# GNN and Mixing layer with routed feed-forward: ScalarE multiplies Mixing's rows by their factors in the feed-forward part

**Profile.** The page is one execution under the profiler, slowest core; times in us unless marked ns, Lnnn a source line. Parts: engine busy times, 40 slices in busy tenths (PEclk is TensorE's granted clock), DMA queues, the critical chain, the costliest instruction groups (busy, mean ns, idle before and its releaser), DMA issues. The chain is left out here.

```text
span 1824.0 us, 24781 instructions
## 1 busy us (share of the span) xinstructions
PE 1498.2 (82%) x5862; PEld 988.7 (54%) x5863; DVE 1514.0 (83%) x2804; ACT 995.5 (55%) x2197; POOL 1079.8 (59%) x960
## 2 busy tenths in 40 slices
PE   5799778888888888888888888888872599899998
PEld 4585345555555555555555555555541366656566
DVE  7573688888888888888888889898985889898977
ACT  2544455566665656565656575747463454455542
POOL 1545637777777777777777777777702673131300
PEclk9896798999999999999999999999996799999999
DMA  9953446667676676767676767676725321111104
GB/s 284 273 164 60 126 132 225 232 230 243 230 236 235 233 238 226 239 228 236 229 238 222 238 228 243 212 249 214 240 107 179 108 85 50 36 35 47 35 1 144
DMA packets 134382, 328.56 MB, mean 180 GB/s; under 512 B 27935, under 2 KB 89023, under 8 KB 127919
## 3 DMA queue, kind: packets, MB, share of 16 engines
q0 software_dynamic: 42384, 121.60, 23.2%
q10 hardware_dynamic: 21038, 125.88, 18.4%
q1 hardware_dynamic: 70896, 80.34, 13.9%
HBM read 193.80 MB, written 133.12 MB: 179 GB/s over the span
## 5 line engine op out<-in xcount | busy, mean ns | idle before, releaser
L1790 POOL DMA_INDIRECT ring<-table_d,src_sb x800 | 882.2, 1103 | 301.5 <-issue 235.5
L2072 PE MATMUL bank<-ring,rS 128*128 128x264 f32 x1600 | 436.4, 415 | 89.8 <-DVE ring L1875 42.0
L2072 PEld LDWEIGHTS bank<-ring,rS 128*128 128x128 f32 x1600 | 303.1, 199 | 235.0 <-issue 158.1
L1973 ACT ACTIVATE ring<-bank 128x264 f32<-128x264 f32 x800 | 301.6, 391 | 176.4 <-PE bank L2072 152.0
L1875 DVE TENSOR_TENSOR ring<-ring,rS 128x1056 f32<-128x1056 f32 x200 | 250.9, 1255 | 1.5 <-ACT rS L1966 1.5
L2547 PE MATMUL bank<-ring,sde 128*128 128x256 f32 x800 | 182.5, 387 | 9.3 <-ACT sde L2486 9.3
L1628 DVE RECIPROCAL r<-r 128x256 f32<-128x256 f32 x104 | 182.0, 1750 | 2.3
L2533 PE MATMUL bank<-sde,ring 128*128 128x512 f32 (+1 forms) x416 | 176.2, 581 | 7.4 <-ACT sde L2486 4.9
L1578 DVE TENSOR_TENSOR r<-r 128x512 f32<-128x512 f32 x169 | 117.0, 692 | 69.6 <-ACT r L1475 29.6
L2547 PEld LDWEIGHTS bank<-ring,sde 128*128 128x128 f32 x800 | 153.7, 194 | 37.6 <-ACT sde L2486 11.5
L1282 PE MATMUL bank<-r,rS 128*128 128x512 f32 x312 | 159.2, 638 | 1.7 <-issue 1.5
(11 more groups left out here) (414 smaller groups left out, 2308.5 us busy)
## 6 DMA issues: line engine op xcount, KB each, us to landing
sums_d<-ring ACTq DMA_DIRECT2D x50, 2176.0 KB, 8.3
rS<-rel_dst_d SPq DMA_DIRECT2D x50, 512.0 KB, 4.0
ring<-table_d,src_sb POOLq DMA_INDIRECT x800
table_d<-sde ACTq DMA_DIRECT2D x13, 544.0 KB, 8.5
sde<-xT SPq DMA_DIRECT2D x13, 512.0 KB, 10.7
r<-x SPq DMA_DIRECT2D x13, 512.0 KB, 10.6
fx_d<-r ACTq DMA_DIRECT2D x13, 512.0 KB, 7.5
rS<-x SPq DMA_DIRECT2D x12, 512.0 KB, 3.6
```

What stands on the lines that cost most here:

```text
L1790: g_.indirect_dma_start(out=rows[:, q, c, :], out_offset=None, in_=L["table_d"], in_offset=bass.IndirectOffsetOnAxis(ap=src_sb[:, t:t + 1] ...
L1973: act(rows[:, q, c, :].rearrange("p (h r) -> p h r", r=ROW)[:, :, 1:ROW], Z[z_of[q * NC + c]].rearrange("p (h r) -> p h r", h=H), ACT.Copy ...
L2072: mm(Z[z_of[n]], S[:, k % 2, e, :], rows[:, q, c, :].rearrange("p (h r) -> p h r", r=ROW)[:, :, 1:ROW], start=True, stop=True)\
```

**Old kernel.**

- time, median of 3 runs (lowest, highest): 1822.91 us (1822.37, 1826.56)
- profiled execution: its own time: 1825.74 us
- profiled execution: span in the trace: 1824.0 us
- busy over the span: PE, DVE, ACT, POOL: 1498.2, 1514.0, 995.5, 1079.8 us
- busy in 1470 to 1500 us: PE, DVE, ACT, POOL: 28.95, 28.67, 14.35, 20.65 us
- busy in 1500 to 1530 us: PE, DVE, ACT, POOL: 26.69, 25.79, 14.66, 15.76 us
- busy in 1530 to 1560 us: PE, DVE, ACT, POOL: 27.61, 28.99, 16.19, 6.24 us
- busy in 1560 to 1590 us: PE, DVE, ACT, POOL: 26.64, 25.64, 15.48, 6.60 us
- busy in 1710 to 1740 us: PE, DVE, ACT, POOL: 30.00, 28.25, 16.83, 10.81 us

**Reference program.**

```python
x = x + gnn(layernorm(x)) + mix(layernorm(x))          # mix returns fx
x = x + ffn(layernorm(x))
...
# end of gnn: division by the softmax sums, residual, layer norm, ELU
out = segment_sum(msgs, dst) + xn
out = (out - mean) / sqrt(var + eps) * gamma + beta
return elu(out)
...
# end of mix: ft is (rows x 256), the factor is one number a row
fx = tanh(norm(ft)) * ft / norm(ft), clipped to norm <= 1 - 1e-5
...
# ffn: the 3124 rows with the best router weight get y
h = gelu(xn2 @ w1 + b1)        # 256 -> 1024
y = (h @ w2 + b2) * weight     # 1024 -> 256
return xn2 + (y where chosen, else 0)
```

**Patch.** The product of `fb` with its factors leaves GpSimd. ScalarE makes it instead, as up to four activations a block (one a tile of 128 x 256, with the factor as `scale`), in the place where `n % 14` is 2. GpSimd's sum waits for it.

```diff
             def rest(b):
 
+                m = len(tiles(b))
+                rest_ready.wait(g, b, 1)
                 xf_in.wait(g, b, 2)
-                m = len(tiles(b))
-                f_of = sc[:, 6, BLK * b:BLK * b + m].unsqueeze(2).to_broadcast([P, m, D])
-                g.tensor_tensor(fb[:, 0:m, :], fb[:, 0:m, :], f_of, ALU.mult).then_inc(rest_ready.sem, 1)
-                rest_ready.wait(g, b, 1)
                 g.tensor_tensor(fb[:, 0:m, :], fb[:, 0:m, :], xf[:, 0:m, :], ALU.add).then_inc(rest_ready.sem, 1)
...
             gathers(0)
             gathers(1)
-            g.wait_ge(f_ready, 1)
             rest(0)
...
+            def scale_fx(b):
+                xf_in.wait(s, b, 2)
+                for j in tiles(b):
+                    ins = act(fb[:, j, :], fb[:, j, :], ACT.Copy, scale=sc[:, 6, BLK * b + j:BLK * b + j + 1])
+                ins.then_inc(rest_ready.sem, 1)
+
...
                     if b < NFB and at == 0:
                         root(b, 1)
+                    elif b < NFB and at == 2:
+                        scale_fx(b)
                     elif b < NFB and at == 4:
                         exp(b)
...
+            s.wait_ge(f_ready, 1)
+            scale_fx(0)
             root(0, 1)
             exp(0)
```

**Predicted.** VectorE, with detours over ScalarE, sets the last stage's pace up to about 1700 us; after 1710 us TensorE alone does. Ramp 1.9 us plus later blocks about 9, less about 5 for ScalarE: 6 us less, 1817 us, range 1809 to 1826.

**After the run.** Run time went down by 1.1%.

The changed kernel takes 1806.69 us, the median of 4 runs (1805.13 to 1808.70), where the kernel before takes 1824.03 us, the median of 4 (1822.37 to 1826.56). The ratio is 0.9892, with a 95% interval of 0.9874 to 0.9909: 1.1% faster. The profiled execution took 1808.70 us and its span is 1807.0 us, 17.0 us less than the span before.

A forecast was written before the change was run, and what follows sets the result against it.

The forecast's parts named there:

- GpSimd's product costs VectorE nearly its whole length: Last stage: VectorE is slowed whenever GpSimd computes, so GpSimd's product of 1.97 us a block costs VectorE nearly that.
- 1.9 us in the ramp before TensorE starts: Ramp of the last stage: removing GpSimd's product saves 1.9 us, all of it on the path.
- About 9 us from the later blocks: Some nine later blocks: up to 1.9 us each, 17 us, counted as about 9 us in the sum.
- the discount from 17 to 9 us: Later blocks: of up to 17 us from removing the product, the sum counts only about 9 us.
- The cap: Later blocks: TensorE can take back no more than the 14 us that it waits.
- ScalarE gives about 5 us back: Four added activations, 1.5 us a block; in about six blocks TensorE waits on ScalarE's queue: up to 9, about 5 us.
- GpSimd's sum slows the steps ahead of the exponential: GpSimd's sum now comes just before VectorE's steps to the exponential and slows those by its own length.
- The strongest way to slower: Product always delays GELUs, sum always hits VectorE's path: nine blocks lose 1 us each, only ramp won, about 1830 us.

**Why the prediction had the right direction and a third of the gain.**

The kernel went from 1824.03 to 1806.69 us, ratio 0.9892; the forecast, from 1822.91 us, was 1817 us with a range of 1809 to 1826. The main cause of the measured gain is that VectorE, whose rows TensorE waits for, no longer stands still beside GpSimd's product: it was busy 16.8 us less and TensorE's stretch, from its first transposes to its last product, was 15.6 us shorter. With only that product taken away (the rows left unscaled, ScalarE not involved) the kernel took 0.9911 of the time before, 16 us less; with a product in two halves put back on GpSimd, 30.5 us in all where the removed one took 25.5 us, whose result nobody reads, the changed kernel gained nothing (0.9991). What was forecast, step by step:

- **GpSimd's product costs VectorE nearly its whole length, as VectorE is slowed whenever GpSimd computes.** Right in kind, too high in size. Of 23.6 us of products in TensorE's stretch, VectorE got 17.1 us back when the product alone was taken away (318.1 us busy, then 301.0 us), about seven tenths. Not every operation of VectorE's is slowed: a reduction took 1.22 us and the row statistics 0.41 to 0.42 us each, whatever GpSimd did. The Trainium skill says in "SBUF — State Buffer", section "Who interferes with whom", that a VectorE instruction with two SBUF inputs contends with a GpSimd instruction that reads SBUF, and that TENSOR_REDUCE never does on trn2. The trace agrees: a two-input step of 1.23 us took 3.26 us beside GpSimd's sum, and the reduction read 1220 ns on average before and after. The same section calls the shared port pair an exclusive lock and says that issue order decides who blocks; in the trace that later step of VectorE's ended 1.08 us after GpSimd's sum did, near its own 1.23 us.
- **1.9 us in the ramp before TensorE starts.** Nearly: from VectorE's first step on the first block to TensorE's first transposes it took 23.7 us instead of 25.0 us, 1.3 us less. In the first block VectorE was stopped by the sum alone, 2.60 us, where it had been stopped for 2.15 and 2.23 us.
- **About 9 us from the later blocks, of 17 us that VectorE gets back in nine of them, capped at the 14 us that TensorE waits for GELUs.** This is the step that failed, and it was a size. Less ScalarE's 5 us the sum had 4 us here; TensorE's stretch became 15.6 us shorter, net of all that ScalarE gave back. The 17 us look right beside the 16.8 us that VectorE got back, but in part by luck: these are of twelve blocks, and 3.0 us of them fell into the last 94.6 us, where TensorE sets the pace and nothing was gained. Where TensorE does wait, VectorE got 13.9 us back, and all of them counted: its idle time there did not grow (24.8 us, then 23.0 us), so its stops had not been made up for in waits that it had anyway. No row stood behind the discount from 17 to 9 us. The cap was too low as well. It took two kinds of TensorE's waits, 14.2 us; two more, for the transposes, make it 20.0 us in all, of which 6.2 us were left after the change, and TensorE's busy time fell 1.8 us besides. A test of this step is the changed kernel with three products on VectorE that nobody reads, 2.1 us a block: it took 1.0003 of the time before, the whole gain lost with GpSimd's and ScalarE's work as it was. But it took 25.6 us of VectorE's time to lengthen the stretch by 14.2 us, as VectorE's idle time fell by 11.4 us. So a discount of nearly a half does hold for time added at that place, and not for the time that the change took away; why the two differ is not shown.
- **ScalarE gives about 5 us back.** Not refuted. Without ScalarE's activations the changed kernel was 2.4 us faster, which the intervals do not tell from 0 or from 5; with twice as many it was 7.8 us slower. The length was a little short: 1.70 us a block instead of 1.5 us, as one activation took 0.50 us where 0.38 us was put. No table load was added (60 in TensorE's stretch before and after). In the net measurement this price is already taken off.
- **GpSimd's sum slows the steps ahead of the exponential.** Right: those two steps rose from 25.3 to 39.6 us in all. But the sum no longer fell on others, and holding product and sum back, both still on GpSimd, to the point where ScalarE scales in the changed kernel left the time as it was (0.9994). What the sum's place alone is worth is left open: without the product the kernel took 0.9911 of the time before with the sum as soon as its rows had arrived, and 0.9879 with the sum held back to that point, with intervals that overlap.
- **The strongest way to slower,** GELUs always late behind the scaling, did not come: TensorE's waits for a GELU fell from 14.2 us to 3.9 us.

The sum with the sizes that were measured: TensorE begins 1.4 us earlier and its stretch is 15.6 us shorter, 17.0 us, which is the difference of the two spans.

**What to carry to other kernels.**

A GpSimd operation that runs beside VectorE is to be priced as VectorE time, here about seven tenths of its length, as long as VectorE works at steps of the kinds that were stretched here. If VectorE feeds the engine that bounds the stage, taking the operation off GpSimd is worth a good part of its length, even though GpSimd itself is idle 41% of the span: 25.5 us of products gone gave 16 us with no other engine taking them over, and 17 us with ScalarE doing them, which the intervals do not tell apart. Before discounting such a gain, look at the idle time of the engine that is relieved, in the part of the stage where it sets the pace, and at all the rows of waits of the engine that it feeds, not only the largest. ScalarE could take the work here, but not twice of it: four activations more in the same place lost 7.8 us of 17.

**What the runs showed of the hardware.**

- The stops go both ways. GpSimd's sum, 2.35 us in the median before, took 3.00 us when a step of VectorE was already running, and VectorE's next step then took 3.26 us instead of 1.23 us.
- Which of VectorE's operations are stopped: a TENSOR_SCALAR of 128x256, 0.41 us in the median of the kernel before, took up to 2.51 us, and a SCALAR_TENSOR_TENSOR of the same size, 0.48 us in the median, up to 2.57 us. The row statistics (BATCH_NORM_STATS2), 128x256 too, stayed between 407 and 422 ns in all of 100.
- Some of TensorE's gaps cost more than their length. From 1500 to 1600 us, where it was busy 90.9 us of 100 in the kernel before, the granted clock was 0.95, that is, part of it at 1.2 GHz instead of 2.4 GHz; with the unread product on GpSimd it was 0.97 there. Over its whole stretch TensorE was busy 347.7 us in the latter for the same matmuls that took 339.8 us in the kernel without any product, at clocks of 0.97 and 0.99. It is not the sum of the waits that decides: those two had 15.1 us and 4.2 us of them, but with the three unread products on VectorE TensorE waited 20.7 us and was busy only 341.9 us, at 0.99. The rows of the kernel before and of the one with the unread product on GpSimd:

```profile
1500.00:1600.00 100.00, 90.94 (x314) 60.19 (x313) 89.67 (x174) 52.39 (x73) 32.83 (x15) 0.95 0.15 47
```

```profile
1500.00:1600.00 100.00, 94.80 (x327) 61.44 (x325) 94.79 (x185) 59.92 (x88) 34.63 (x20) 0.97 0.14 45
```

- An activation of 128x256 that scales by a factor a row, SBUF to SBUF, took 499 ns on average, and four in a row 1.70 us together. Others of the same shape without such a factor took 417 ns from SBUF (the squares of Mixing's rows) and 383 ns from PSUM (the eviction of y), so reading SBUF alone does not explain the difference to the eviction; how much of it the factor is was not separated.
